# Attention stage: row maxima half a batch in front of the scores, placed by quarters; DRAM writes split by halves of the heads

## The diff under test

The maxima of a batch are computed half a batch in front of its scores: the first half of its pairs in the second half of the iteration before, the second half beside the first half of its own scores. Within a pair of turns the score now comes first. Maxima are turned, negated and placed by quarters of the pairs, straight from SBUF into the row of the queries. Each write to `spilled` becomes two, one for each half of the heads (one half of the partitions). The batch is spilled and expanded one iteration later, and the order of the DMA queue's work is new. The negation and the copy of the values go from VectorE to ScalarE. The steps of the `misc_ps` users are renumbered, the routing, combining and statistics on VectorE are cut into parts on separate steps, and GpSimd does its routing work ahead of the rotation.

The changed lines below are, in order, those of the constants, the ring's order, the DMA queue, TensorE and ScalarE.

```diff
-    M_B, V, XT, Q, QR, K, KR = 1, 3, 7, 11, 15, 19, 23
-    NORM = (27, 29, 32, 35)
-    M_A, BACK, PROJECT = 38, 41, 45
-    TAKE, COMBINE, STATISTICS, NORMALISE = 1, 41, 45, 53
-    ROUTE_STATISTICS, ROUTE_NORMALISE, ROUTE_XT, LOGITS, COUNT, EXPONENT = 50, 57, 59, 62, 25, 5
+    LAG = PAIRS // 2
+    QUARTER = PAIRS // 4
+    COUNT, NORM, BACK, PROJECT, V, ROUTE_XT, LOGITS = 1, (7, 10, 13, 16), 21, 24, 28, 38, 41
+    XT, Q, QR, K, KR = 45, 48, 51, 56, 59
+    TURN = (54, 4, 19, 35)
+    POSITIONS, GATES, CHOICE = (2, 4, 6), (9, 12, 15), (42, 44, 46, 47, 50, 53, 54)
+    ROUTE_STATISTICS, ROUTE_NORMALISE, EXPONENT = (27, 29), 33, 5
+    TAKE, COMBINE, STATISTICS, NORMALISE = 1, (18, 20, 22, 23), (30, 32), 36
...
+        def maximum_in(t, n):
+            now, nxt = t.after(0), t.after(1)
+            if nxt and nxt.u == 0:
+                return (nxt, n) if n < LAG else None
+            if n < LAG:
+                return (now, n + LAG) if now else None
+            return (nxt, n - LAG) if nxt else None
+
+        ALONE, LAST = LAG, B * PAIRS - LAG
         def max_turn(at, n):
-            return n if at.u == 0 else PAIRS + 2 * PAIRS * (at.u - 1) + 2 * n
+            i = at.u * PAIRS + n
+            return i if i < ALONE else ALONE + 2 * (i - ALONE) + 1
         def score_turn(at, n):
-            return PAIRS + 2 * PAIRS * at.u + (n if at.u == B - 1 else 2 * n + 1)
+            i = at.u * PAIRS + n
+            return ALONE + (2 * i + 0 if i < LAST else LAST + i)
...
-                def place_max(at, half):
-                    sp.wait_ge(m_negated, at.u * 2 + half + 1)
-                    sp.dma_start(max_spilled[at.par, half].rearrange("a s i q -> (a s i) q"),
-                                 neg_max[half][:].bitcast(F32)).then_inc(max_spill_done[half], 16)
-                    sp.wait_ge(max_spill_done[half], 16 * (at.u + 1))
+                def place_max(at, q):
+                    sp.wait_ge(m_negated, at.u * 4 + q + 1)
                     for par in range(2):
                         row = 64 * par + MAX_ROW
-                        sp.dma_start(qx[at.par][row:row + 1, half * HALF:(half + 1) * HALF, :].bitcast(F32),
-                                     max_spilled[at.par, half, par].rearrange("s i q -> s (i q)").unsqueeze(0)
-                                     ).then_inc(m_placed[at.par][half], 16)
+                        sp.dma_start(qx[at.par][row:row + 1, 2 * q:2 * q + 2, :].bitcast(F32),
+                                     neg_max[q][8 * par:8 * par + 8, :].bitcast(F32)).then_inc(m_placed[at.par][q], 16)
...
                         for part, source in enumerate((hi[n], lo[n], hi[n])[:2 + n]):
-                            sp.dma_start(spilled[at.par, n, :, part].rearrange("a d s t -> a (d s) t"),
-                                         source[:].bitcast(F32)).then_inc(spill_done[at.par], 16)
+                            for par in range(2):
+                                sp.dma_start(spilled[at.par, n, par, part].rearrange("d s t -> (d s) t"),
+                                             source[64 * par:64 * par + 64, :].bitcast(F32)).then_inc(spill_done[at.par], 16)
...
                 def iteration(t):
+                    if at := t.after(1):
+                        spill(at)
+                    if at := t.after(0):
+                        place_max(at, 1)
+                    if at := t.after(1):
+                        sp.wait_ge(spill_done[at.par], SPILLS * (at.pair + 1))
+                        if prev := t.after(-1):
+                            sp.wait_ge(score_done, (prev.u + 1) * PAIRS)
+                        expand(at, 0)
+                    if at := t.after(0):
+                        place_max(at, 2)
+                    if at := t.after(1):
+                        expand(at, 1)
...
+                        place_max(at, 3)
...
+                    if at := t.after(1):
+                        place_max(at, 0)
...
-                        if nxt and k % 2:
-                            score_for_max(nxt, k // 2)
                         if now and k % 2:
                             score(now, k // 2)
+                        if (of := maximum_in(t, k // 2)) and k % 2:
+                            score_for_max(*of)
...
+                        for q in range(4):
+                            at = now if q else nxt
+                            if at and k == TURN[q] + 1:
+                                act.wait_ge(m_turned, at.u * 4 + q + 1)
+                                act.wait_ge(m_placed[1 - at.par][q], 32 * (at.pair + at.par))
+                                nc.scalar.activation(neg_max[q][:], misc_ps[0:16, 0:P], ACT.Copy,
+                                                     scale=-1.0).then_inc(m_negated, 1)
+                        if nxt and k == V + 1:
+                            act.wait_ge(v_done, nxt.u + 1)
...
+                            nc.scalar.copy(vx[nxt.par][:, :, :, 0:DH],
+                                           misc_ps[:].rearrange("p (i h d) -> p i h d", i=NT, h=H)
+                                           ).then_inc(v_copied, 1)
```

More of the change, by code:

```diff
@@ L59, in statistics, with gather_statistics @@
     def statistics(self, dve, at):
-        nc, u, pair, par = self.nc, at.u, at.pair, at.par
+        self.gather_statistics(dve, at)
+        self.aggregate(dve, at)
+    def gather_statistics(self, dve, at):
+        nc, par = self.nc, at.par
         self.wait_for_x(dve, at)
@@ L732, in heads_stage @@
         vx = [sb(f"vx{k}", [P, NT, H, 32]) for k in range(2)]
-        row_max = sb("row_max", [P, 2, 2, HALF, NT])
-        neg_max = [sb(f"neg_max{k}", [32, P], F32R) for k in range(2)]
+        row_max = sb("row_max", [P, 4, 2, 2, NT])
+        neg_max = [sb(f"neg_max{q}", [16, P], F32R) for q in range(4)]
         prob = [sb(f"prob{k}", [P, 2, T]) for k in range(4)]
@@ L754, in heads_stage @@
         expanded = [[sem(f"expanded{k}{half}") for half in range(2)] for k in range(2)]
-        m_placed = [[sem(f"m_placed{k}{half}") for half in range(2)] for k in range(2)]
+        m_placed = [[sem(f"m_placed{k}{q}") for q in range(4)] for k in range(2)]
         kept = [sem(f"kept{k}") for k in range(2)]
@@ L765, in heads_stage @@
         spilled = nc.dram_tensor(f"{name}_spilled", [2, 2, 2, 3, DH, SLOTS, T], F32).ap()
-        max_spill_done = [sem(f"max_spill_done{half}") for half in range(2)]
-        max_spilled = nc.dram_tensor(f"{name}_max_spilled", [2, 2, 2, HALF, NT, P], F32).ap()
-        SPILLS, EXPANDS = 5 * 16, 10 * 16
+        SPILLS, EXPANDS = 10 * 16, 10 * 16
         def rows(buf, head):
@@ L786, in wait_for_ring @@
                 return
-            if before < PAIRS:
+            if before < ALONE:
                 pe.wait_ge(row_max_done, before + 1)
[L789 to L794, removed]
+            elif before < ALONE + 2 * LAST:
+                i, second = divmod(before - ALONE, 2)
+                if second == 0:
+                    pe.wait_ge(exp_done, i + 1)
+                else:
+                    pe.wait_ge(row_max_done, ALONE + i + 1)
             else:
-                pe.wait_ge(row_max_done, (u + 1) * PAIRS + place // 2 + 1)
+                pe.wait_ge(exp_done, before - ALONE - LAST + 1)
         with nc.Block(no_gpsimd_drain=True) as block:
@@ L847, in iteration @@
                 def iteration(t):
-                    if at := t.after(4):
-                        norm.load(sp, at)
-                        norm.fetch(sp, at)
+                    if at := t.after(1):
[11 more added lines that the diff above has]
+                        expand(at, 1)
+                    if at := t.after(-1):
+                        sp.wait_ge(y_done[at.par], at.pair + 1)
+                        sp.dma_start(dst_v[at.u], y[at.par][:]).then_inc(y_stored[at.par], 16)
                     if at := t.after(0):
@@ L855, in iteration @@
                         sp.dma_start(res[at.par][:], src_v[at.u]).then_inc(res_loaded[at.par], 16)
[L856 to L872, removed]
+                        place_max(at, 3)
+                    if at := t.after(4):
+                        norm.load(sp, at)
+                        norm.fetch(sp, at)
                     if at := t.after(3):
@@ L884, in iteration @@
                 def iteration(t):
+                    if at := t.after(-2):
+                        router.scatter(pool, at)
+                    if at := t.after(-1):
+                        y_norm.root(pool, at)
+                    if at := t.after(3):
+                        norm.root(pool, at)
                     if at := t.after(0):
@@ L928, in score @@
                     wait_for_ring(pe, score_turn(at, n))
-                    if n % (PAIRS // 2) == 0:
-                        pe.wait_ge(m_placed[at.par][n // (PAIRS // 2)], 32 * (at.pair + 1))
+                    if n % QUARTER == 0:
+                        pe.wait_ge(m_placed[at.par][n // QUARTER], 32 * (at.pair + 1))
                     for low in range(2):
```

(176 more changed lines are left out.)

117 lines of the change are left out of this document (53 added, 64 removed).

## The program it belongs to

```python
x = x + 0.5 * moe(layernorm(x))
# attention with 16 heads: d_head = 8, t = 512
qkv = layernorm(x) @ w_qkv
q, k = apply_rope(q, cos, sin), apply_rope(k, cos, sin)
scores = einsum('bhqd,bhkd->bhqk', q, k) / sqrt(8)
out = einsum('bhqk,bhkd->bhqd', softmax(scores), v)
x = x + out @ w_out + b_out
x = x + 0.5 * moe(layernorm(x))      # its routing is done inside the attention stage
```

## Baseline

| what | value |
|---|---|
| median of three runs | 1264.18 us |
| profiled execution, its own time | 1264.35 us |
| span of the profile | 1262.6 us |
| granted TensorE clock, mean of the span | 0.882 of full speed |
| busy in the span: TensorE / VectorE / ScalarE | 876.7 / 820.5 / 571.5 us |
| busy from 700 to 750 us (heads stage, steady): TensorE / VectorE / ScalarE | 40.2 / 40.4 / 29.4 of 50 us |
| first and last matmul of a row maximum or score in the heads stage | 307.7 and 855 us |

### Its profile

The page is one execution under the profiler, slowest core; times in us unless marked ns, Lnnn a source line. Parts: engine busy times, 40 slices in busy tenths (PEclk is TensorE's granted clock), DMA queues, the critical chain, the costliest instruction groups (busy, mean ns, idle before and its releaser), DMA issues. The chain is left out here.

```text
span 1262.6 us, 19652 instructions
## 1 busy us (share of the span) xinstructions
PE 876.7 (69%) x5056; PEld 497.1 (39%) x5057; DVE 820.5 (65%) x2290; ACT 571.5 (45%) x1045; POOL 404.5 (32%) x457
## 2 busy tenths in 40 slices
PE   2221999422558798878797978784399926759957
PEld 1121888301122233333333333223288813436634
DVE  5555666642948688979787868524566638647655
ACT  0002555630026565656564646671355515525546
POOL 4675566320102020404040402022666621111123
PEclk9999999755759898989898989995599967879979
DMA  9412333216160617262626251000233223212034
GB/s 220 71 49 74 91 89 89 80 56 109 47 118 35 119 38 125 50 126 51 107 45 102 51 94 29 19 26 26 68 94 87 81 94 109 74 43 66 27 91 117
DMA packets 115670, 97.40 MB, mean 77 GB/s; under 512 B 19184, under 2 KB 103152, under 8 KB 113520
## 3 DMA queue, kind: packets, MB, share of 16 engines
q1 hardware_dynamic: 106896, 78.45, 27.6%
q0 software_dynamic: 8704, 18.11, 5.1%
HBM read 54.76 MB, written 41.48 MB: 76 GB/s over the span
## 5 line engine op out<-in xcount | busy, mean ns | idle before, releaser
L1140 DVE TENSOR_REDUCE heads_row_max<-heads_ring_ps 128x2 f32<-128x1024 f32 x256 | 307.0, 1219 | 113.5 <-PE heads_ring_ps L952 87.0
L1076 ACT ACTIVATE heads_prob<-heads_ring_ps 128x1024 f32<-128x1024 f32 x256 | 260.9, 1024 | 221.5 <-PE heads_ring_ps L933 219.4
L952 PE MATMUL heads_ring_ps<-heads_kx,heads_qx 64*128 64x512 f32 x512 | 131.2, 513 | 73.9 <-DMA heads_qx<-heads_kx 61.4
L933 PE MATMUL heads_ring_ps<-heads_qx,heads_kx 64*128 64x512 f32 x512 | 118.1, 465 | 59.8 <-DVE heads_row_max L1140 46.2
L921 PE MATMUL heads_value_ps<-heads_prob,heads_vx 128*32 128x512 f32 x1024 | 145.7, 643 | 9.5 <-ACT heads_prob L1076 9.3
L952 PEld LDWEIGHTS heads_ring_ps<-heads_kx,heads_qx 64*128 64x128 f32 x512 | 50.9, 197 | 208.1 <-issue 152.5
L1306 POOL DMA_INDIRECT moe_b_sorted_x<-route_xn,route_at_now x64 | 66.9, 1045 | 85.9 <-DVE route_at_now L1427 55.9
L933 PEld LDWEIGHTS heads_ring_ps<-heads_qx,heads_kx 64*128 64x128 f32 x512 | 50.0, 195 | 110.9 <-DVE heads_row_max L1140 78.8
L1700 POOL DMA_INDIRECT moe_a_sorted_y<-moe_a_expert_y,moe_a_expert_place x72 | 69.1, 959 | 49.0 <-issue 29.6
L1700 POOL DMA_INDIRECT moe_b_sorted_y<-moe_b_expert_y,moe_b_expert_place x72 | 69.2, 961 | 43.3 <-issue 31.1
L1306 POOL DMA_INDIRECT moe_a_sorted_x<-route_xn,route_at_now x64 | 65.9, 1030 | 32.1 <-issue 24.5
(11 more groups left out here) (309 smaller groups left out, 1882.4 us busy)
## 6 DMA issues: line engine op xcount, KB each, us to landing
heads_qx<-heads_spilled SPq DMA_DIRECT2D x64, 128.0 KB, 4.2
heads_kx<-heads_spilled SPq DMA_DIRECT2D x64, 128.0 KB, 6.2
heads_spilled<-heads_hi SPq DMA_DIRECT2D x24, 256.0 KB
moe_a_expert_x<-moe_a_sorted_x SPq DMA_DIRECT2D x72, 66.0 KB
moe_b_expert_x<-moe_b_sorted_x SPq DMA_DIRECT2D x72, 66.0 KB
heads_result<-moe_a_sorted_y SPq DMA_DIRECT2D x8, 512.0 KB, 6.5
heads_spilled<-heads_lo SPq DMA_DIRECT2D x16, 256.0 KB
ffn_a_result<-moe_b_sorted_y SPq DMA_DIRECT2D x8, 512.0 KB, 4.4
```

The source lines that it names most:

```text
L933: last = nc.tensor.matmul(ring_ps[score_turn(at, n) % 3][:, low, :], rows(kx[at.par], head)[:, c * P:(c + 1) * P], rows(qx[at.par], head), ...
L952: last = nc.tensor.matmul(ring_ps[max_turn(at, n) % 3][:, low, :], rows(qx[at.par], head)[:, tile * P:(tile + 1) * P], rows(kx[at.par], he ...
L1076: nc.scalar.activation(prob[n % 4][:], ring_ps[score_turn(now, n) % 3][:], ACT.Exp, scale=float(DH) ** -0.5).then_inc(exp_done, 1)
L1140: nc.vector.tensor_reduce(row_max[:, half, :, slot % HALF, tile], ring_ps[max_turn(nxt, n) % 3][:], AX_X, ALU.max).then_inc(row_max_done, 1)
```

## A guess before measuring

The heads stage, about 600 us, was taken as bound by its start, steady part and end: 38 plus 28 less 4 us gives 62, taken as 64 us with placements avoiding DRAM; forecast 1200 us, range 1168 to 1238 us.

## Measured

Run time went down by 4.3%.

The changed kernel takes 1210.68 us, the median of four runs (1199.65 to 1214.52), against 1263.27 us before, now the median of four runs: a ratio of 0.957, 95% interval 0.950 to 0.963. The profiled execution took 1214.52 us, its span is 1212.7 us, its mean granted clock 0.886.

The account below looks back on a forecast made before the run.

Parts of the forecast that it names:

- the stage's start: Heads stage: split writes and half a batch of maxima alone bring the first scores near 324 instead of 362 us, 38 us gained.
- the steady part: Heads iterations: shorter ring waits, VectorE sets the pace with lighter, cut work; 62 to about 58 us each, 28 us gained.
- the end: Last batch: half its scores run beside maxima, two pairs taking 3.25 instead of 2.61 us; about 4 us lost.
- The write reaches few engines: Write to DRAM: reaches about two of 16 engines for some 20 us; split by halves of the heads, some 5 us.
- The 2 us that it added for placements no longer going through DRAM: Heads stage: placements that no longer go through DRAM raise the summed gain from 62 to 64 us.
- The strongest way to a slower time: Split writes stay at two engines: late expansion and queued quarter placements cost about 10 us in each of seven iterations; near 1280 us.

## Afterwards

### Why the prediction was right, and where a term was off

The prediction was 1200 us (1168 to 1238), from three terms: 38 us at the stage's start, 28 us in the steady part, 4 us lost at the end. Measured: 1210.68 us, 0.957 of the time before, by 36.6, 28.4 and -12.6 us. Direction and range hold; the term of the end was mis-sized.

**The main cause is the write to DRAM, the second the ring's order.** With only the write split, the kernel before fell from 1260.67 to 1222.31 us. With the score put first in the ring as well, and nothing else, it took 1209.53 us, against 1263.65 us of the kernel before beside it: a ratio of 0.957, the whole gain. The lead of half a batch, the straight placement by quarters and the cut VectorE work, which are most of the change's lines, together bring nothing measurable on top; one by one they were not tried. In the profiled executions, what they save at the start, about 5 us (first score at 328 against 333 us), they lose at the end (last batch 58.3 against 44.8 us).

**The write reaches few engines: borne out.** The prediction read 20 us of DMA engines a tenth to a fifth busy as a write on about two of 16 engines, and expected some 5 us for it when split. In the changed kernel the expansion is issued 5.5 us after the keys' write begins (388.3 to 393.8 us); with the old write in it, 20.4 us. The traces do not name the engines. The Trainium skill, "DMA: Bandwidth & Descriptors", section "Why a DMA increments its semaphore by 16 and not by 1", says that the number of engines comes from the outermost dimension that is not 1 in the two access patterns; the old write's DRAM side leads with the two halves. The trace agrees: 50 GB/s and a tenth busy before, peaks of eight and nine tenths after. The same page's "Rules for kernel authors" calls splitting a transfer by partition halves useless, as the halves only share the 16 engines that one transfer of 128 partitions would use. For this write one transfer was not as fast: the split alone gained 38 us, and the measurement decides.

**The start: right in size, the credit not.** The prediction gave about 15 of its 38 us to the earlier first maximum and got the rest from half a batch of maxima running alone in place of a whole one. By the landmarks the two parts came so: 13.8 us, and 22.8 us from the first maximum to the first score. But the split write alone, with a whole batch of maxima still ahead, gives 31.3 of the 36.6 us, as it also ends the second batch's wait of 12.0 us. The shorter lead does cut the time from first maximum to first score (33.9 us, with the split write alone 44.1), but in the changed order the first maximum comes 4.9 us later (293.9 against 289.0 us).

**The steady part: right in size, two causes and not one.** The prediction put the 28 us down to the shorter wait in the ring and to VectorE's lighter and cut work, with VectorE setting the pace. The ring is shown: putting the maximum first again costs 20 us there, and the 0.86 us wait returns. The relief of VectorE is not needed: with the split write, the score first and VectorE's work uncut the seven iterations take 417.9 us, against 416.3. Nor does VectorE set the pace: it is busy 350.9 of those 416 us, TensorE 362.2, and TensorE's largest wait is for the exp, 30.5 us. What the prediction left out was 23.4 us of small DMA waits in this part. The split write removes them all, and 12.7 us of that arrives. The 2 us that it added for placements no longer going through DRAM no run shows: the waits for those placements, 12.3 us, were gone with the split write alone.

**The end: 4 us forecast, 12.6 us measured.** The step that failed took the last batch's second half as unchanged; it took 30.3 us in place of 21.7. The new steps had moved the last transposes and the projection out of it into the first half. TensorE waited 0.57 us for an exp and 1.46 us for ScalarE's copy, and from about 779 us it ran at half clock, the 1.2 GHz level, until the scores' end. A second profile of the changed kernel shows the same, and so does the one with the old write put back (30.2 us, mean granted clock 0.62). With the 16 scores computed twice the clock stayed at 2.4 GHz and the stretch fell from 30.3 to 24.4 us, with more work, so the low clock is what made it long. The Trainium skill, "TensorE: Matmul & The Clock Gate", section "What's actually happening", puts it as "the default state is throttled, and activity releases the throttle"; this run agrees. Why the clock fell stays open: with the maximum first in the ring, the same steps and the same two waits (0.57 and 1.45 us), the 16 scores took 23.3 us at full clock. The profiles with the fall are each of the slowest of four executions, so at the median the loss may be smaller. The other 4.0 us, in the first half with maxima beside its scores, were as forecast; the prediction's own rows, eight times 0.64 us, would have made 5.1.

**The strongest way to a slower time: real, and larger than priced.** The prediction held that with writes still on two engines the time would end near 1280 us: a late expansion, with the placements queued behind the writes, would cost about 10 us in each of seven iterations. With the old write in the new order it was 1316.5 us. The waits were as priced, 72.7 us in seven iterations, all of them for the placements; after the first, no expansion was waited for. But the iterations grew by 92.1 us: TensorE was also busy about 22 us longer with the same matmuls, at a mean granted clock of 0.87 instead of 0.96, which was not in the price. The first score came another 16.9 us later (344.7 against 327.8 us).

### What to carry to other kernels

A DMA that keeps a tenth of 16 engines busy for 20 us may be slow by its shape, as here; look at its outermost dimension before rescheduling around it, and note that small urgent transfers behind it in the queue pay as well (72.7 us here). In a shared ring, the order in which two streams take turns decides who waits for whom; turning it is a small edit, worth 13 to 20 us here. When work is moved out of a stretch to fill another, look at the granted clock of what it leaves: here TensorE fell to half its clock there in three profiles, and the stretch took 8.6 us more.

### What the runs showed of the hardware that was not expected

More work made a stretch shorter: 16 scores computed twice took 24.4 us at a granted clock of 1.00, computed once 30.3 us at a mean of 0.62. In the kernel with the maximum first in the ring, the same 16 scores, computed once and without the added work, took 23.3 us at a granted clock of 1.00. Its longest wait in the stretch was the same, 1.45 against 1.46 us. So neither the new steps nor these waits make the clock fall under every order of the ring; what decides was not tried.
